# A hybrid block on eight cores: another order of the work, shorter runs of products, and identity products ahead of waits in head and tail

**Profile.** How to read it: one execution, slowest core, us unless ns; L and a number is a source line. 1 busy time by engine, 2 the same in 40 slices (tenths; PEclk the granted TensorE clock), 3 DMA queues, 4 the chain that set the end, 5 groups by cost and what they waited for, 6 DMA issues and landing times. The chain is left out here.

```text
span 946.6 us, 18534 instructions; the slowest of 8 cores (932.7 to 946.6 us)
## 1 busy us (share of the span) xinstructions
PE 842.0 (89%) x7256; PEld 657.6 (69%) x7256; DVE 523.4 (55%) x1194; ACT 398.4 (42%) x733; POOL 390.9 (41%) x403
## 2 busy tenths in 40 slices
PE   4799999999899999999899998999899999884564
PEld 3667677777686867868686866878687776663453
DVE  4756875855576454755576544856476454333132
ACT  5715704923374304833375314833357133232211
POOL 2284386265334353156433354254452553112211
PEclk9599899999988887899887888889987887777775
DMA  8100000000000000000000000000000000000000
GB/s 236 57 1 2 1 12 2 2 12 1 12 2 1 12 1 13 1 12 1 13 1 1 13 1 12 2 1 13 1 13 1 1 1 1 13 0 1 11 1 11
DMA packets 9109, 11.76 MB, mean 12 GB/s; under 512 B 2192, under 2 KB 7056, under 8 KB 8896
## 3 DMA queue, kind: packets, MB, share of 16 engines
q1 hardware_dynamic: 9024, 10.58, 3.7%
HBM read 8.48 MB, written 2.10 MB: 11 GB/s over the span
## 5 line engine op out<-in xcount | busy, mean ns | idle before, releaser
L1139 DVE SCALAR_TENSOR_TENSOR y<-bank,w_conv,y 128x256 f32<-128x256 f32 x288 | 117.3, 477 | 13.7 <-ACT y L861 12.9
L491 PE MATMUL bank<-Pb,kv 64*64 64x256 f32 x768 | 114.3, 422 | 5.4 <-issue 2.9
L810 ACT ACTIVATE xn<-xres,ln_nb,ln_rs 128x256 f32<-128x256 f32 x48 | 26.3, 598 | 195.3 <-POOL ln_nb L1504 195.3
L1544 POOL TENSOR_TENSOR qE<-qT,expG 128x512 f32<-128x512 f32 x32 | 41.4, 1293 | 111.8 <-ACT qT L881 98.7
L1231 DVE SCALAR_TENSOR_TENSOR x<-bank,qT 128x512 f32<-128x512 f32 x64 | 43.6, 690 | 72.3 <-PE bank L496 68.3
L491 PEld LDWEIGHTS bank<-Pb,kv 64*64 64x64 f32 x768 | 51.6, 143 | 43.0 <-issue 23.9
L1222 DVE TENSOR_TENSOR Pb<-bank,M 128x512 f32<-128x512 f32 x96 | 63.7, 683 | 23.9 <-PE bank L479 20.9
L1589 POOL TENSOR_TENSOR Hst<-Hst,expG 128x1024 f32<-128x1024 f32 x28 | 53.7, 1916 | 47.3 <-PE bank L496 41.4
L479 PE MATMUL bank<-x,kT 128*128 128x256 f32 x256 | 72.3, 415 | 0.9 <-DVE x L1231 0.9
L936 ACT ACTIVATE expG<-bank 128x512 f32<-128x512 f32 x32 | 19.0, 592 | 124.3 <-PE bank L496 112.4
L419 PE MATMUL bank<-xT_hi,w_qkv_lo 128*128 128x260 f32 x192 | 64.0, 333 | 7.7 <-DVE y L1139 4.8
(11 more groups left out here) (170 smaller groups left out, 1969.9 us busy)
## 6 DMA issues: line engine op xcount, KB each, us to landing
xin<-in_x SPq DMA_DIRECT2D x8, 256.0 KB, 2.8
out_x<-xres SPq DMA_DIRECT2D x8, 256.0 KB, 2.2
w_o<-in_w_o SPq DMA_DIRECT2D x1, 1024.0 KB, 7.8
expG<-in_w_qkv SPq DMA_DIRECT2D x3, 256.0 KB, 5.0
oT<-in_w_qkv SPq DMA_DIRECT2D x3, 256.0 KB, 5.5
uT<-in_w_in SPq DMA_DIRECT2D x1, 512.0 KB, 9.7
sg<-in_w_in SPq DMA_DIRECT2D x1, 512.0 KB, 9.4
w_out<-in_w_out SPq DMA_DIRECT2D x1, 512.0 KB, 9.2
```

Of the source, the lines that this page charges most:

```text
L491: mm = pe.matmul(psum(use)[hs, p * REP * CT:(p + 1) * REP * CT], kv[hs, n % 2, p, t, m, :], Pb[hs, Pi, p * REP:(p + 1) * REP, :], start=p ...
L1139: ins = dve.scalar_tensor_tensor(acc, psum(("qkv", c))[:, i + 1:i + 1 + BT], w_conv[:, c, i:i + 1], acc, ALU.mult, ALU.add)
L1544: return pool.tensor_tensor(dst[:], src, expG[:, :, t * CT:(t + 1) * CT], ALU.mult)
```

**Old kernel.**

| what | before |
|---|---|
| time, median of 3 runs | 947.71 us (946.75 to 947.98) |
| the profiled execution: time; span of its slowest core | 948.64 us; 946.6 us |
| PE busy | 842.0 us, 89% of the span |
| DVE, ACT, POOL busy | 523.4, 398.4, 390.9 us |
| mean granted clock, die 0 and die 1 | 0.851, 0.867 |
| median span, die 0 and die 1 | 944.6, 935.9 us |

**Reference program.**

```python
# attention: 16 query heads, 4 key heads, head size 64; qkv through a causal conv of 4 taps and silu
g = -jnp.exp(A_log) * jax.nn.softplus(x @ Wa + dt_bias); alpha = sigmoid(x @ Walpha); beta = sigmoid(x @ Wb)
def step(carry, inp):                      # over 1024 tokens
    Hkk, Hkv = carry
    d = jnp.exp(gt)[..., None, None]
    Hkk = d * Hkk + kt[..., :, None] * kt[..., None, :]
    Hkv = d * Hkv + kt[..., :, None] * vt[..., None, :]
    xq = qt
    for _ in range(2):
        xq = qt - 0.25 * jnp.einsum('bhk,bhkl->bhl', xq, Hkk)
    return (Hkk, Hkv), jnp.einsum('bhk,bhkv->bhv', xq, Hkv)
o = o * alpha[..., None]; o = o * rsqrt(mean(o * o) + 1e-6) * norm_w;  o @ Wo

# feed-forward (twice): mixes each token with the one before
out = sigmoid(xr @ W_r.T) * (square(relu(xk @ W_k.T)) @ W_v.T)

# state space: conv of 4 taps, silu, then a linear scan over the tokens
h = 0.95 * h + 0.05 * (u @ W_B.T);  y = (h @ W_C.T + D * u) * silu(gate);  layernorm(y @ W_out.T + x) * gamma + beta

x = x + attention(layernorm(x)); x = x + ffn(layernorm(x)); x = x + ssm(layernorm(x)); x = x + ffn(layernorm(x))
```

**Change tried.** Another order, and identity products in front of waits.

The order of PE's `step` changes, and with it those of ACT, DVE and POOL and the list of uses of every bank. `attention_out`, 32 products in a row before, is now four calls of 8, and `ssm_out` two calls of 8; other work stands between them. The state-space inputs, 42 products in a row before (`ssm_in` 1, 3, 2, `ssm_gate_in` 0, 1), are in pieces of 12 or less with other products between them. The second feed-forward (`ffn_keys`, `ffn_receptance`, `ffn_values` of 4, 24 products in a row, with 8 of `s3` and `s2` behind them) now has `transposes`, `a1` in between. The projections `qkv` 0 to 4 (30 products) stand together, where 0 to 3 did. `s3(2)` and `o(2)` move from the end of a step to the beginning of the next. `keep_busy` is new: for the uses and blocks in `IDLE` alone (blocks 0 and 1, and 6 and 7), PE multiplies the 128 x 128 identity by itself into the bank, which is free, before it waits for the data of the task; the wait for the bank is moved ahead of that for the data. The task's own products then start the bank anew.

```diff
--- before.py
+++ after.py
@@ -52,21 +52,29 @@
...
+IDLE = {("gcol", 0): 30, (("gbc", 1), 0): 5, ("gcol", 1): 10, (("bc", 3), 0): 5, (("bc", 1), 7): 3, ("wo", 7):
+        5, (("in", 0), 6): 3, ("out", 6): 7, (("xt", 4), 6): 31, (("r", 4), 6): 13, (("xt", 2), 7): 4, (("v",
+        4), 6): 4, (("xt", 3), 7): 23, (("in", 0), 7): 13, ("bu", 7): 6, ("out", 7): 7, (("xt", 4), 7): 31,
+        (("r", 4), 7): 13, (("k", 4), 7): 4, (("v", 4), 7): 4}
@@ -385,10 +393,16 @@
         @block.tensor
         def _(pe):
+            def keep_busy(use, n):
+
+                for _ in range(IDLE.get((use, n), 0)):
+                    pe.matmul(psum(use)[:, 0:P], ident[:], ident[:], start=True, stop=True)
+
             def transposes(use, n, src, ln):
 
+                pe.wait_ge(*fill(use, n))
+                keep_busy(use, n)
                 pe.wait_ge(*ln_done[ln].at(n, 1))
-                pe.wait_ge(*fill(use, n))
                 for k in range(DK):
                     for j in range(NJ):
                         mm = pe.transpose(psum(use)[:, k * BT + j * P:k * BT + (j + 1) * P],
@@ -443,8 +457,9 @@
 
                 if n == 0:
                     pe.wait_ge(*loaded(w_mid))
+                pe.wait_ge(*fill("gcol", n))
+                keep_busy("gcol", n)
                 pe.wait_ge(*g_steps.at(n, 3))
-                pe.wait_ge(*fill("gcol", n))
                 for c in range(NC):
                     for h, hs in halves:
                         mm = pe.matmul(psum("gcol")[hs, c * COLS:(c + 1) * COLS], gsum[:, c % 2 * CT:(c % 2 + 1) * CT],
@@ -559,26 +575,29 @@
                                        start=i == 0, stop=i == NT - 1)
                 mm.then_inc(full_sem("ms"), 1)
 
-            def attention_out(n):
-
-                if n == 0:
-                    pe.wait_ge(*late_ready.at(0, 2))
-                for g in range(4):
-                    pe.wait_ge(*drained(("bc", g), n))
-                pe.wait_ge(*fill("wo", n))
-                for j in range(NJ):
-                    for i in range(NT):
-                        mm = pe.matmul(psum("wo")[:, j * D:(j + 1) * D], oT[:, i, j * P:(j + 1) * P], w_o[:, i, :],
-                                       start=i == 0, stop=i == NT - 1)
-                mm.then_inc(full_sem("wo"), 1)
+            def attention_out(part, n):
+
+                if part == 0:
+                    if n == 0:
+                        pe.wait_ge(*late_ready.at(0, 2))
+                    for g in range(4):
+                        pe.wait_ge(*drained(("bc", g), n))
+                    pe.wait_ge(*fill("wo", n))
+                j = part // 2
+                for i in range(part % 2 * NT // 2, (part % 2 + 1) * NT // 2):
+                    mm = pe.matmul(psum("wo")[:, j * D:(j + 1) * D], oT[:, i, j * P:(j + 1) * P], w_o[:, i, :],
+                                   start=i == 0, stop=i == NT - 1)
+                if part == 2 * NJ - 1:
+                    mm.then_inc(full_sem("wo"), 1)
 
             def ffn_receptance(L, m):
 
                 use = ("r", L)
                 if m == 0:
                     pe.wait_ge(*late_ready.at(0, 4))
+                pe.wait_ge(*fill(use, m))
+                keep_busy(use, m)
                 pe.wait_ge(*f_mix[L].at(m, 2))
-                pe.wait_ge(*fill(use, m))
                 for j in range(NJ):
                     for k in range(DK):
                         mm = pe.matmul(psum(use)[:, j * D:(j + 1) * D], mixed[:, 0, k, j * P:(j + 1) * P], f_r[:, k, :],
...
@@ -644,139 +667,162 @@
...
-            def ssm_out(m):
-
-                pe.wait_ge(*gated3.at(m, 2))
-                pe.wait_ge(*fill("out", m))
-                for j in range(NJ):
-                    for e in range(NE):
-                        mm = pe.matmul(psum("out")[:, j * D:(j + 1) * D], yT[:, e, j * P:(j + 1) * P], w_out[:, e, :],
-                                       start=e == 0, stop=e == NE - 1)
-                mm.then_inc(full_sem("out"), 1)
+            def ssm_out(j, m):
+
+                if j == 0:
+                    pe.wait_ge(*fill("out", m))
+                    keep_busy("out", m)
+                    pe.wait_ge(*gated3.at(m, 2))
+                for e in range(NE):
+                    mm = pe.matmul(psum("out")[:, j * D:(j + 1) * D], yT[:, e, j * P:(j + 1) * P], w_out[:, e, :],
+                                   start=e == 0, stop=e == NE - 1)
+                if j == NJ - 1:
+                    mm.then_inc(full_sem("out"), 1)
 
             def step(n):
                 newest, one_back, two_back = at_work(n)
                 m, l = n - 1, n - 2
+                if one_back:
+                    s3(2, m)
+                    a2(3, m)
                 if newest:
                     transposes("xt1", n, xn1, 1)
                 if one_back:
-                    a2(3, m)
+                    o(2, m)
                 if newest:
                     gates(n)
+                if one_back:
+                    s3(3, m)
+                if newest:
                     qkv(0, n)
                     qkv(1, n)
                     qkv(2, n)
                     qkv(3, n)
-                if one_back:
-                    s3(3, m)
-                if newest:
                     qkv(4, n)
+                if one_back:
+                    o(3, m)
+                if newest:
                     qkv(5, n)
-                if one_back:
-                    o(3, m)
-                if newest:
-                    turn("kt", keys, 1, n)
                     qkv(6, n)
                     qkv(7, n)
-                if two_back:
-                    ffn_keys(2, l)
-                if one_back:
-                    head_means(m)
-                if newest:
+                    turn("kt", keys, 1, n)
                     qkv(8, n)
                     qkv(9, n)
+                if two_back:
+                    ffn_keys(2, l)
+                if newest:
+                    qkv(11, n)
                     qkv(10, n)
+                if one_back:
+                    head_means(m)
+                    new_state(3, m)
+                if two_back:
+                    ffn_receptance(2, l)
+                if newest:
                     decay_columns(n)
                     spread("gbc", g2, 1, n)
+                if two_back:
+                    ffn_values(2, l)
+                if newest:
                     spread("gbc", g2, 0, n)
-                    qkv(11, n)
+                if one_back:
+                    spread("bc", sc2, 3, m)
+                if newest:
                     spread("gbc", g2, 3, n)
+                if one_back:
+                    spread("bc", sc2, 0, m)
+                    spread("bc", sc2, 2, m)
+                if newest:
+                    spread("gbc", g2, 2, n)
+                    s1(0, n)
+                    add_mask(0, n)
+                if one_back:
+                    spread("bc", sc2, 1, m)
+                if newest:
                     add_mask(1, n)
-                    spread("gbc", g2, 2, n)
-                if two_back:
-                    ffn_receptance(2, l)
-                    ffn_values(2, l)
-                if newest:
+                    add_mask(2, n)
+                    turn("vt", values, 2, n)
                     add_mask(3, n)
-                    add_mask(2, n)
-                    add_mask(0, n)
-                    turn("vt", values, 2, n)
-                if one_back:
-                    new_state(3, m)
-                    spread("bc", sc2, 0, m)
-                if newest:
-                    s1(0, n)
-                if one_back:
-                    spread("bc", sc2, 2, m)
+                if one_back:
+                    attention_out(0, m)
                 if newest:
                     s1(1, n)
-                if one_back:
-                    spread("bc", sc2, 1, m)
-                    spread("bc", sc2, 3, m)
+                if two_back:
+                    transposes(("xt", 3), l, xn, 3)
                 if newest:
                     s1(2, n)
+                if one_back:
+                    attention_out(1, m)
+                if newest:
                     a1(0, n)
+                if two_back:
+                    ssm_in(0, l)
+                    ssm_in(1, l)
+                if one_back:
+                    attention_out(2, m)
+                if two_back:
+                    ssm_in(2, l)
+                if newest:
+                    s2(0, n)
+                if two_back:
+                    ssm_in(3, l)
+                if newest:
                     new_state(0, n)
-                    s2(0, n)
-                if one_back:
-                    attention_out(m)
-                if two_back:
-                    transposes(("xt", 3), l, xn, 3)
-                if newest:
                     a2(0, n)
+                if one_back:
+                    attention_out(3, m)
+                if two_back:
+                    ssm_gate_in(0, l)
```

(163 more changed lines are left out.)

148 lines of the change are left out of this document (61 added, 87 removed), and 9 rows, old and new, of the table PLACES_OF.

**Estimate beforehand.** PE was taken as the limit in the middle, with its clock deciding, not the order of waits. Gains of 41 + 8 + 4 - 1 + 3 = 55 us off 947.7 gave 893 us, 8 times in 10 between 862 and 947.

**After the run.** The kernel now needs 9.2% less time.

| what | before | after |
|---|---|---|
| time | 947.8 us (946.8 to 948.0) | 859.1 and 861.5 us |
| ratio to before | | 0.908 (0.905 to 0.911) |
| span of the slowest core | 946.6 us | 859.6 us |
| mean granted clock, die 0 and die 1 | 0.851, 0.867 | 0.992, 0.994 |
| gates of block 0 to gates of block 7 (core 1) | 682.5 us | 631.9 us |

The ratio holds for executions in which no core of the new kernel fell to a granted clock of 0.81. "Gates" are the first products of a block's step, `gates(n)`; they serve here as marks in time. The head is what lies ahead of the gates of block 2, the tail what lies behind those of block 7.

The account below looks back on a forecast made before the run.

Parts of the forecast that it names:

- PE is busy at either clock, so the order of waits decides little in the middle: Middle: PE is busy 95 to 100% of most stretches at 1.00 or 0.81; reordering may take 3 of 16.2 us of waits.
- Half of the falls will go, and at 0.81 they cost 0.19 of their time, 83 us: Middle: 435 us at clock 0.81 cost 0.19 x 435 = 83 us; half of that, 41 us, was counted as gain.
- The falls start in the run of 32 products of the second feed-forward: Middle: the clock falls to 0.81 at 253, 467 and 686 us, each 3 to 5 us into this run.
- The longer projection run may make new falls, in every step: Projections, every step from the second: some 100 us more at 0.81 adds 19 us, leaves 12 of other gains: 955 us.
- Identity products in head and tail: 8 and 4 us gained, 1 us lost: Tail work at clock 0.50 would run at 0.81, saving 8 us; head saves 4; identity products in waits cost 1.

**Why the prediction had the direction and one of two mechanisms, and was too small.**

The main cause, stated outright: the kernel before ran most of its middle at a granted clock of 0.81, in three falls of about 161 us in every core, and the new order has none in the executions that the ratio rests on. The mean clock went from 0.85 to 0.99. These falls were worth 45 to 50 of the 87.5 us. In the old order two of them cost 34 us (from the gates of block 2 to those of block 7, 535.5 us in a core with two and 501 in a core without), and the third, in the tail, 11 to 16 us. In one execution of the new kernel a pair of cores with one fall early on took 19 us more than a pair without; three times that would overstate it, since PE is busy in only 194 of the tail's 252 us. On another chip one execution of the kernel before had no core with a fall (clock 0.94 to 0.95) and took 897.5 us, 50 us less. The rest of the gain is the order of the waits, 29 to 34 us, and the identity products, 8 us.

**PE is busy at either clock, so the order of waits decides little in the middle.** This is the step that failed. It was priced at 3 us. On one chip, with no fall and no identity product in them, four steps took 400.3 us in the old order and 378.8 us in the new one. Of these 21.5 us, 10.6 are idle time of PE: its waits for the normalised rows went from 15.1 us, the longest 3.0, to 5.8, the longest 1.0. The other 10.9 are busy time of PE with the same products, as the clock went to 0.50 behind waits of the old order (mean clock 0.98) and not of the new one (1.00). Such products count as busy in the profile, so PE's share of 95 to 100% hid them. The head gives back 6.5 us (165.4 us to the gates of block 2 without identity products, for 158.9). What is left of the 87.5 us when the falls and the identity products are taken off, 29 to 34 us, is the order's, so some 14 to 19 of it lie in the step ahead of these four and in the tail; that part is a difference and was not measured alone. The kernel before without falls (897.5 us) against the new order without falls and without identity products (868.4 us) gives 29 us as well, on two different chips.

**Half of the falls will go, and at 0.81 they cost 0.19 of their time, 83 us.** Three errors partly met, so that this term came out near its measured size by luck. In the executions of the ratio all of the falls went, and not half. Their time was counted as 435 us, with the third only up to 800 us; the three last 485. And their price was too high: a step at 0.81 takes 112.8 us and one without a fall about 100, so a fall costs about a ninth of its time. Products over the full array stretch nearly in full (2.27 us for 1.89), but waits and the small tiles don't (32 products of 64 columns take 1.25 us for 1.10). Counted were 41 us, measured 45 to 50.

**The falls start in the run of 32 products of the second feed-forward.** Right as a place in the middle: all 12 falls of a pair there began in it. It isn't a sufficient cause. With its 24 products of the feed-forward put back in a row in the new order none of 23 passes ended in a fall; with all long runs put back two of 22 did. Splitting that run in the old order took the falls of the middle away on a chip where every execution of the kernel before had them. But on another chip splitting only the other runs went without falls as well. Both splits let PE wait more elsewhere. So the run is where these falls begin, and whether one does depends on more: on what goes before the run, on the chip or on the execution. What the deciding quantity is, and which part of the new order keeps the clock up, stays open. The Trainium skill, "TensorE: Matmul & The Clock Gate", in the note under "Seeing it yourself", tells of a peak-current limiter that takes a whole die to 13/16 of the clock once three cores run dense matmuls, and holds it while the load lasts. By the level, 0.81, the trace agrees. It differs in two points: here pairs of cores fell, in one execution with the other pair of the die at 1.00; and each fall ended after about 161 us with PE as busy as before.

**The longer projection run may make new falls, in every step.** It didn't: no fall of any trace began in a projection run of 24 or 30 products. All of these are F32R products, as are the 42 of the state-space inputs, in which no fall of the middle began either; but in the tail of the old order, where 48 of these stand in a row, three pairs of cores in two traces fell at or just behind their end. So falls aren't tied to fp32 products. A new place for a fall did turn up, another than the one feared: in three traces of the new order (one of the kernel itself, two with its feed-forward run put back) one pair fell at 121 to 122 us, in step 1, where 8 products of the output projection, 8 scores and 8 of the output projection stand in a row, since the work that parts them in later steps doesn't exist yet. The new kernel had falls in seven of ten executions, and their median is 879 us. The 87.5 us are what it gains without them.

**Identity products in head and tail: 8 and 4 us gained, 1 us lost.** Taken out, they cost 8 us, nearly all in the tail (226.0 us from the last block's gates on for 216.5, clock 0.87 for 0.99). In the head one block lost 5.9 us and the next won 5.2. Put into the old order with the same table, they gave no gain: 953.9 us at best against 949.0. They are tied to the waits of the order they were placed for.

The sum as it was predicted, 41 + 8 + 4 - 1 + 3 = 55 us, is against 45 to 50 for the falls, 29 to 34 for the order and 8 for the identity products, together 87.5 us. The forecast of 893 us and the lower end of its range, 862, were both too high; the time was 859.1 and 861.5 us.

**What to carry to other kernels.**

Where PE is busy all the time, read its granted clock in short pieces, core by core, before reading waits: more than half of this gain was a clock that no wait list shows. Price a wait of 3 us on PE with the slow clock that can follow it: here the waits and the clock at 0.50 behind them cost the old order about 5 us a step, half of it each, and moving one task in a tuned order, without moving what DVE and ACT do for it, cost 3 to 9 us a step without any fall and ate most of what the better clock gave. Ask also of a kernel that avoids falls how near it is to one, and look for long rows in the first steps, where the work that parts them is missing: the new kernel had a fall in some pair of cores in five of six executions on one chip.

**What the runs showed of the hardware that was not expected.**

- A fall to 0.81 lasted 160 to 162 us in every trace, whatever PE did in it; only the end of the kernel cut one short.
- Cores fell in pairs (0 and 1, 2 and 3, 4 and 5, 6 and 7), not one by one and not always by die: in one execution cores 6 and 7 had a fall and cores 4 and 5 none.
- Chips differ: the kernel before took 949 us on one and 897 to 930 us on another, with the same program, and the slower cores are those with the lower mean clock (0.84 to 0.89 on the first, 0.88 to 0.95 on the second).
- PE's clock went to 0.50 with PE busy after some single waits of about 3 us (14 of 24 in the profile of the kernel before), and stayed there for 3 to 7 us.
